# Score products of 32 rows in the retention layer, and the mask of the first cross layer in 64x64 tiles

## The chip, the cores and the metric

The kernel runs as one program on one core of a Trainium2 chip. The metric is the device time of one execution in microseconds; of several runs the median counts. A core has five engines that run side by side, each working through its own instructions in order: TensorE (PE in the profile, its weight loads PEld), VectorE (DVE), ScalarE (ACT), GpSimd (POOL) and SyncE (SP), which here issues the DMA transfers. They wait for each other through semaphores. Matrices lie in SBUF, a memory of 128 partitions; TensorE writes its products to PSUM, whose banks hold 512 numbers of 4 bytes in each partition.

## What is computed

The reference is a decoder of two levels on `x` of 8 batches, 256 rows and 256 columns: retention, cross attention with a mask, a mixture of experts, then self attention, cross attention without a mask and a second mixture of experts. Each part is added to `x`. The change touches the first two parts:

```python
# retention, 16 heads of 16 columns, on the layer norm of x
Q, K, V = heads(x @ Wq), heads(x @ Wk), heads(x @ Wv)
G = swish(x @ Wg + bg)
scores = einsum('bhtd,bhsd->bhts', Q, K) / scale
ret = einsum('bhts,bhsd->bhtd', scores * Dmask, V)      # Dmask: decay, causal
ln = (ret - mu) / sqrt(var + eps) * gamma + beta
x = x + (ln * G) @ Wo + bo
# cross attention on the layer norm of x; mask is 256 x 256, the same for all batches and heads
scores = einsum('bhqd,bhkd->bhqk', q, k) / sqrt(16)
scores = where(mask, -1e9, scores)
x = x + concat(softmax(scores) @ v) @ Wo + bo
```

Numbers are 32-bit floats. Wide products are made of three products of rounded parts, a high one (`hi`) and the rest (`lo`): lo by hi, hi by lo, hi by hi.

## The kernel before

The six layers run one after the other. Within a layer a software pipeline runs over the 8 batches, and the order of each engine's work is written out by hand.

**Retention** (`retention_layer`, the first 231 us of the span). `seq_steps` (L36) runs steps 0 to 8: step 0, a loop over steps 1 to 6, step 7, step 8. In step s the engines do the heads of batch s, the front of batch s+1 (layer norm, transposes hT, projections of Q, K, V and of the gate) and the back of batch s-1 (normalising, gating, output projection), spread over k = 0 to 15. On VectorE each k holds, in this order: the front's piece, one gated score tile `PT` (L413: a score in PSUM times the decay mask `keep`), the back's piece. On TensorE: scores of two heads (each even k, L537), value products (k = 5, 9, 13, and 1 of the next step, L553), the front's piece, the back's piece.

A head has only 16 columns, so the rows of several heads lie together in one group of rows, and the keys are copied with the other heads' rows set to zero. There are `KH` = 4 copies in `KT` (copy e keeps the heads with number e modulo 4) and groups of `ROWS` = 64 rows; a score product contracts 64 rows, and the two heads of a pair lie in rows 0 to 63 and 64 to 127. Copy e is made by ScalarE (`KT_hi`, L451, at the steps `K_HI`) with the column `parity[:, e]` of zeros and ones as its scale, and VectorE makes the rest (`KT_lo`, L367, at the steps `K_LO`). The keys of batch s+1 are made in step s, and the scores of batch s+1 wait for all of them.

The back of a batch: VectorE normalises into `Y` (L387, k = 6), GpSimd multiplies by gamma (L292) and adds beta (L295), VectorE gates it (`Y * 0.5 * swish`, L393, two pieces at k = 9; it is called the gated product below), TensorE transposes Y (L574, k = 11), ScalarE and VectorE split the result (`YT_hi` L468, `YT_lo` L397), TensorE projects it (k = 13), VectorE adds it to x (L403). GpSimd's order in a step is: the front's layer norm, the back's, then gamma and beta, then `q_low` (L299, the low part of the queries).

**First cross layer** (`cross_layer` with `masked=True`, about 232 to 480 us). Sixteen heads are eight pairs p, so there are 64 steps. Each computes the scores twice: turned (`T2`, keys on the partitions, for the exponent on ScalarE, L1688) and straight (`S2`, for the maximum on VectorE, L1577). The products contract at most 50 rows; the two heads kk of a pair lie in rows 0 and 64 and on. T2 and S2 are two PSUM banks each, one bank per head, and there is one of each, so T waits for the exponent of the step before (`s_exp`), and S for the maximum of the step before (`s_max`). In `scores_T` the mask, turned and in bf16 (`masknegT`, 128 x 512), is added in PSUM by a product with the 128 x 128 identity, once per bank (L1817). Between the steps TensorE does other batches' work: values (L1852), projections, transposes. The maximum is turned and split into rows (`MR`), which go through DRAM into the rows 48 and 49 of `Qs`.

SyncE stores K and Q to DRAM and loads them back in stacked form (`k_store`, `k_load` and so on); its order is the loop `for s in range(-3, BATCH)` at L1443.

Of the kernel before, what the change touches and what calls it, by code (L numbers as in the profile page):

```python
# [10 lines left out]
ALU = mybir.AluOpType  # L11
# [127 lines left out]
def retention_layer(nc, name, x, consts, w, next_loads):  # L139
# [1 line left out]

    dh = 16
    HPT = P // dh
    KH = 4
    ROWS = KH * dh
    VROWS = 2 * dh
    PTW = 3 * P
# [5 lines left out]
    NF = len(USES)  # L153
    BACK_STEPS = 15
    ORDER = [8 * tile + hd for tile in range(2) for hd in (0, 4, 2, 6, 1, 5, 3, 7)]
    K_HI, K_LO = (9, 11, 12, 13), (10, 12, 13, 14)

    def emptied(b, j):

# [4 lines left out]
    with ExitStack() as ctx:  # L164
# [13 lines left out]
        Q_all = sb("Q_all", [P, DT, SEQ])  # L178
        K_all = sb("K_all", [P, DT, SEQ])
        keep = sb("keep", [P, PTW])  # L180
        stats = sb("stats", [P, TT, 6])
        mv = sb("mv", [P, TT, 2])
        vareps = sb("vareps", [P, TT])
# [46 lines left out]
        s_pt = sem("pt")  # L230
        s_av = sem("av")
        s_setup = sem("setup")
        s_oe = sem("oevac")
        s_ot = sem("o_transposed")
        s_st2 = sem("stats2")
# [79 lines left out]
        def _(dve):  # L315
# [9 lines left out]
            def front(k, b, par):  # L325
# [36 lines left out]
                if k in K_LO:  # L362

                    e = K_LO.index(k)
                    dve.wait_ge(s_khi, b * KH + (e + 1))
                    hi, lo = (c[:, e, :, :] for c in KT[par])
                    dve.scalar_tensor_tensor(lo, K_all[:, :, :], consts["parity"][:, e:e + 1], hi, ALU.mult, ALU.subtract)\  # L367
                       .then_inc(s_klo, 1)
                if k == 15:

# [4 lines left out]
            def back_part(k, b, par):  # L375
                if k == 3:
                    dve.wait_ge(s_ot, b + 2)
                    for t in range(TT):
                        dve.bn_stats(stats2[:, t, :], BB[:, t * DM:(t + 1) * DM]).then_inc(s_st2, 1)
                    dve.wait_ge(s_st2, b * 2 + 2)  # L380
                    dve.sem_inc(s_tick, 1)
                    for t in range(TT):
                        dve.bn_aggr(mv2[:, t, :], stats2[:, t, :]).then_inc(s_mom2, 1)
                if k == 6:
                    dve.wait_ge(s_rstd2, b + 1)
                    for t in range(TT):
                        dve.tensor_scalar(Y[:, t, :], BB[:, t * DM:(t + 1) * DM], mv2[:, t, 0:1], rstd2[:, t:t + 1],  # L387
                                          ALU.subtract, ALU.mult).then_inc(s_y1, 1)
                if k == 9:
                    dve.wait_ge(s_sw, b + 1)  # L390
                    for t in range(TT):
                        dve.wait_ge(s_y3, b * 2 + t + 1)
                        dve.scalar_tensor_tensor(Y[:, t, :], Y[:, t, :], 0.5, swish2[par][:, t, :], ALU.mult, ALU.mult)\  # L393
                           .then_inc(s_y4, 1)
                if k == 12:
                    dve.wait_ge(s_ya, b + 1)
                    dve.tensor_tensor(YT[1][:, :, :].rearrange("p a b -> p (a b)"), BB[:, :],  # L397
                                      YT[0][:, :, :].rearrange("p a b -> p (a b)"), ALU.subtract).then_inc(s_yl, 1)
                if k == 14:
                    dve.wait_ge(s_out, b + 2)  # L400
                    dve.wait_ge(s_xb, b * 2 + 2)
                    xs = x[:, ds(b * 2, 2), :].rearrange("p a n -> p (a n)")
                    dve.tensor_tensor(xs, BB[:, :], xs, ALU.add).then_inc(s_x, 1)  # L403
# [14 lines left out]
            for k in range(HEADS):  # L418
                if k == 3:
                    dve.wait_ge(s_load, LOADED)  # L420
                    for n in range(5):
                        dve.wait_ge(s_whi, n + 1)
                        dve.tensor_tensor(split[n][1][:, :, :], (raws + [wo])[n][:, :, :], split[n][0][:, :, :], ALU.subtract)\
                           .then_inc(s_wlo, 1)
                front(k, 0, 0)
# [5 lines left out]
        def _(act):  # L431
            def front(k, b, par):
# [15 lines left out]
                if k in K_HI:  # L448
                    e = K_HI.index(k)
                    act.wait_ge(s_fd, emptied(b, 2)[1])  # L450
                    act.activation(KT[par][0][:, e, :, :].rearrange("p a b -> p (a b)"),  # L451
                                   K_all[:, :, :].rearrange("p a b -> p (a b)"), ACT.Copy,
                                   scale=consts["parity"][:, e:e + 1]).then_inc(s_khi, 1)
                if k == 14:
                    act.wait_ge(s_fd, emptied(b, NF - 1)[1])
                    await_ge(act, s_sw, b)
# [820 lines left out]
def cross_layer(nc, name, x, consts, w, raws, masked):  # L1277
# [15 lines left out]
    with ExitStack() as ctx:  # L1293
# [33 lines left out]
        if masked:  # L1327
# [6 lines left out]
            maskneg = sb("maskneg", [P, TT, SEQ])  # L1334
            summed = sb("summed", [P, 2, TT, SEQ])
            masknegT = sb("masknegT", [P, TT, SEQ], BF16)

        k_rows = nc.dram_tensor(f"{name}_k_rows", (DT, 2, HD, PAIRS, SEQ), F32).ap()
        q_rows = nc.dram_tensor(f"{name}_q_rows", (DT, 2, HD, PAIRS, SEQ), F32).ap()
# [47 lines left out]
        def _(sp):  # L1387
# [51 lines left out]
            for n in range(3):  # L1439
                for kk in range(2):  # L1440
                    sp.dma_start(Ks[n][64 * kk + KQ:64 * kk + KM, :, :].bitcast(F32), ones[:, :, :].bitcast(F32))\
                      .then_inc(s_ones, 16)
            for s in range(-3, BATCH):  # L1443
                if real(s + 2):
                    k_load(s + 2)
                if real(s):
# [325 lines left out]
        def _(pe):  # L1772
# [28 lines left out]
            def scores_T(b, p):  # L1801
# [11 lines left out]
                                         Ks[b % 3][r, p, st * P:(st + 1) * P], Qs[b % 3][r, p, :],  # L1813
                                         start=(st == 0 or not masked), stop=not masked, skip_group_check=True)
                if masked:
                    for kk in range(2):
                        last = pe.matmul(T2[:, kk * BANK:(kk + 1) * BANK], ident_bf[:, :], flat(masknegT[:, :, :]),  # L1817
                                         start=False, stop=True, skip_group_check=True)
                last.then_inc(s_T, 1)

            def scores(b, p):
# [736 lines left out]
```

## Time and profile before

| | us |
|---|---|
| median of 3 runs | 1847.13 |
| lowest, highest | 1846.45, 1847.49 |
| profiled execution, its own time | 1849.68 |
| span of the profiled execution | 1847.8 |

The page of the profile gives the busy share of the whole span: PE 85%, PEld 72%, DVE 68%, ACT 51%, POOL 33%. These are averages over six layers with different limits; the two layers at issue are read by stretches. In the rows further below times are microseconds from the start of the span. A row of the order in time gives the start, the busy time, the engine, the line, the operation, what it writes and reads, how many instructions are merged, and in brackets how long the engine had been idle and what ended that.

### The profile page before, as it was taken

The page shows a single profiled execution, that of the slowest core. Times are in us where ns is not written, and L with a number is a line of the kernel's source. Part 1 is how long each engine was busy: PE and PEld are TensorE (multiplying, and loading weights), DVE is VectorE, ACT ScalarE, POOL GpSimd, SP SyncE. Part 2 cuts the span into 40 slices and gives each one's busy share as a digit, 9 for nine tenths or more (in the row PEclk, how much of TensorE's full clock was granted, in tenths as well). Part 3 has the DMA queues.
Part 4 walks back from the last instruction along what each step waited for, and adds up shares of the span by engine and source line. Part 5 has one row for each costly group of instructions (what it writes and reads, how often), then busy time and mean ns, then how long its engine had stood idle before and what let it go on. Part 6 is the DMA issues. An engine that isn't in the chain of part 4 may idle for free. (4 is left out here: it accounts for less than half of the span.)

```text
span 1847.8 us, 37605 instructions
## 1 busy us (share of the span) xinstructions
PE 1576.9 (85%) x13744; PEld 1323.6 (72%) x13744; DVE 1248.8 (68%) x3317; ACT 935.2 (51%) x2256; POOL 608.2 (33%) x812
## 2 busy tenths in 40 slices
PE   4989659998669999937999999967888659999996
PEld 3777545664369999936777778745665349999996
DVE  3899566776479989835555555444766478888885
ACT  2222125554347777724555555542665336666663
POOL 1233132230113223215655665531221113334342
PEclk9999768999879999969999999995999869999998
DMA  4000055551457787830000000006662236667664
GB/s 142 1 1 0 1 124 127 120 112 24 135 188 201 218 228 207 261 84 1 2 1 1 1 2 1 1 20 151 139 135 61 96 110 203 196 185 211 189 199 98
DMA packets 123579, 193.07 MB, mean 104 GB/s; under 512 B 14617, under 2 KB 97241, under 8 KB 120281
## 3 DMA queue, kind: packets, MB, share of 16 engines
q1 hardware_dynamic: 108816, 170.89, 31.3%
q0 software_dynamic: 14592, 19.93, 6.1%
q8 instruction: 104, 1.70, 0.4%
q14 instruction: 67, 0.54, 0.1%
HBM read 154.94 MB, written 37.75 MB: 104 GB/s over the span
## 5 line engine op out<-in xcount | busy, mean ns | idle before, releaser
L976 PE MATMUL e_U<-e_XT_lo,e_WU_hi 128*128 128x256 f32 (+1 forms) x1032 | 298.7, 289 | 2.9 <-DVE e_XT_lo L1205 2.9
L977 PE MATMUL e_U<-e_XT_hi,e_WU_hi 128*128 128x256 f32 (+1 forms) x1032 | 292.7, 284 | 0.0
L978 PE MATMUL e_U<-e_XT_hi,e_WU_lo 128*128 128x256 f32 (+1 forms) x1032 | 292.4, 283 | 0.0
L863 POOL DMA_INDIRECT e_y<-e_YS,e_to_u x76 | 121.3, 1596 | 378.2 <-DVE e_YS L1215 185.3
L976 PEld LDWEIGHTS e_U<-e_XT_lo,e_WU_hi 128*128 128x128 f32 (+1 forms) x1032 | 192.9, 187 | 6.6 <-DVE e_XT_lo L1205 3.6
L977 PEld LDWEIGHTS e_U<-e_XT_hi,e_WU_hi 128*128 128x128 f32 (+1 forms) x1032 | 192.9, 187 | 0.0
L978 PEld LDWEIGHTS e_U<-e_XT_hi,e_WU_lo 128*128 128x128 f32 (+1 forms) x1032 | 192.8, 187 | 0.0
L1197 DVE TENSOR_TENSOR e_WU_lo<-e_WU,e_WU_hi 128x512 fp32r<-128x512 f32 (+1 forms) x258 | 172.2, 668 | 14.5
L2254 ACT ACTIVATE a_PR<-a_S,a_negmax 128x128 f32<-128x128 f32 (+1 forms) x256 | 105.8, 425 | 138.1 <-DVE a_negmax L2186 107.6
L1688 ACT ACTIVATE x_PT<-x_T 128x1024 f32<-128x1024 f32 x128 | 130.8, 1022 | 74.7 <-PE x_T L1817 49.2
L1029 ACT ACTIVATE e_WU_hi<-e_WU 128x512 fp32r<-128x512 f32 (+1 forms) x258 | 155.5, 603 | 0.0
L994 PE MATMUL e_Y<-e_WD_hi,e_H_lo 128*128 128x256 f32 x516 | 147.9, 287 | 1.0 <-DVE e_H_lo L1245 1.0
L995 PE MATMUL e_Y<-e_WD_hi,e_H_hi 128*128 128x256 f32 x516 | 145.8, 283 | 0.0
L996 PE MATMUL e_Y<-e_WD_lo,e_H_hi 128*128 128x256 f32 x516 | 144.7, 280 | 0.0
L2102 POOL TENSOR_TENSOR a_PR<-a_PR,a_rinv 128x128 f32<-128x128 f32 (+1 forms) x256 | 122.7, 506 | 61.9 <-DVE a_rinv L2190 61.9
L1577 DVE CUSTOM_DVE_ANT_0 x_summed<-x_S,x_maskneg 128x256 f32<-128x256 f32 x256 | 93.2, 420 | 40.4 <-PE x_S L1833 39.6
L2185 DVE TENSOR_REDUCE a_negmax<-a_S 128x1 f32<-128x128 f32 x128 | 35.9, 280 | 124.1 <-PE a_S L2366 124.1
L1245 DVE TENSOR_TENSOR e_H_lo<-e_HT,e_H_hi 128x256 fp32r<-128x256 f32 (+1 forms) x258 | 107.4, 416 | 2.9 <-ACT e_H_hi L1059 2.9
L1200 DVE TENSOR_TENSOR e_WD_lo<-e_WD,e_WD_hi 128x256 fp32r<-128x256 f32 (+1 forms) x258 | 107.6, 417 | 0.0
L1059 ACT ACTIVATE e_H_hi<-e_HT 128x256 fp32r<-128x256 f32 (+1 forms) x258 | 105.1, 407 | 3.4 <-DVE e_HT L1241 1.7
L1030 ACT ACTIVATE e_WD_hi<-e_WD 128x256 fp32r<-128x256 f32 (+1 forms) x258 | 104.8, 406 | 0.0
L1054 ACT ACTIVATE e_HT<-e_U 128x256 f32<-128x256 f32 x138 | 52.7, 382 | 101.1 <-PE e_U L978 101.1
(380 smaller groups left out, 4496.2 us busy)
## 6 DMA issues: line engine op xcount, KB each, us to landing
e_WU<-in_L_ffn_w SPq DMA_DIRECT2D x30, 1024.0 KB, 8.2
e_WU<-in_L_ffn_up_proj SPq DMA_DIRECT2D x23, 704.0 KB, 4.3
e_WU<-in_L_ffn_gate_proj SPq DMA_DIRECT2D x23, 704.0 KB, 5.7
e_WD<-in_L_ffn_w SPq DMA_DIRECT2D x15, 1024.0 KB, 12.8
e_WD<-in_L_ffn_down_proj SPq DMA_DIRECT2D x23, 640.0 KB, 7.6
x_k_rows<-x_K SPq DMA_DIRECT2D x16, 512.0 KB, 2.9
x_Ks<-x_k_rows SPq DMA_DIRECT2D x32, 256.0 KB, 4.3
x_q_rows<-x_Q SPq DMA_DIRECT2D x16, 512.0 KB, 2.9
```

The source lines that it names most:

```text
L863: pool.indirect_dma_start(out=y_rows, out_offset=where, in_=YS[n][:, t, :], in_offset=None, compute_op=ALU.add).then_inc(s_ys[n], 16)
L976: pe.matmul(o, hi, XT_lo[n][:, kk, :], start=(kk == 0), stop=False)
L977: pe.matmul(o, hi, XT_hi[n][:, kk, :], start=False, stop=False)
L978: last = pe.matmul(o, lo, XT_hi[n][:, kk, :], start=False, stop=(kk == DT - 1))
L994: pe.matmul(o, lo, WD_hi[0:size, m, :], start=(m == 0 and t == 0), stop=False, skip_group_check=True)
L995: pe.matmul(o, hi, WD_hi[0:size, m, :], start=False, stop=False, skip_group_check=True)
L996: last = pe.matmul(o, hi, WD_lo[0:size, m, :], start=False, stop=(m == NM - 1), skip_group_check=True)
L1029: act.activation(WU_hi[:, :, c:c + size], WU[n][:, :, c:c + size], ACT.Copy).then_inc(s_wuh, 1)
L1197: dve.tensor_tensor(WU_lo[:, :, c:c + size], WU[n][:, :, c:c + size], WU_hi[:, :, c:c + size], ALU.subtract).then_inc(s_wul, 1)
L1200: dve.tensor_tensor(WD_lo[0:size, m, :], WD[n][0:size, m, :], WD_hi[0:size, m, :], ALU.subtract).then_inc(s_wdl, 1)
L1688: act.activation(PT[n % RING][:, :, :, :].rearrange("p k t s -> p (k t s)"), T2[:, :], ACT.Exp, scale=SC)\
L2102: pool.tensor_tensor(p_, p_, rinv[:, n % RS, t:t + 1].broadcast_to([P, P * (t + 1)]), ALU.mult)\
```

## The change

Three things are done. First, `KH` is 2 and so `ROWS` is 32: two copies of the keys, by the parity of the head, and score products that contract 32 rows; the two heads of a pair lie in the groups 0 and 64 or 32 and 96. `K_HI` and `K_LO` have two entries each. The scale of a copy is the new tile `side`, the sum of columns e and e+2 of `parity`, made once by VectorE ahead of the split of the weights. Second, the gated product of VectorE moves from k = 9 to k = 10. Third, the mask of the first cross layer is added by four products of 64 x 64 weights with 512 columns: the diagonal quarters of the identity take `masknegT` into bank 0, the other two take `masknegT_swapped`, whose halves of partitions are exchanged, into bank 1. The swapped copy is made by two DMAs that SyncE issues at s = -1, and TensorE waits for them ahead of the first of these products.

```diff
--- before.py
+++ after.py
@@ -141,7 +141,7 @@
 
     dh = 16
     HPT = P // dh
-    KH = 4
+    KH = 2
     ROWS = KH * dh
     VROWS = 2 * dh
     PTW = 3 * P
@@ -153,7 +153,7 @@
     NF = len(USES)
     BACK_STEPS = 15
     ORDER = [8 * tile + hd for tile in range(2) for hd in (0, 4, 2, 6, 1, 5, 3, 7)]
-    K_HI, K_LO = (9, 11, 12, 13), (10, 12, 13, 14)
+    K_HI, K_LO = (9, 11), (10, 12)
 
     def emptied(b, j):
 
@@ -178,6 +178,7 @@
         Q_all = sb("Q_all", [P, DT, SEQ])
         K_all = sb("K_all", [P, DT, SEQ])
         keep = sb("keep", [P, PTW])
+        side = sb("side", [P, KH])
         stats = sb("stats", [P, TT, 6])
         mv = sb("mv", [P, TT, 2])
         vareps = sb("vareps", [P, TT])
@@ -230,6 +231,7 @@
         s_pt = sem("pt")
         s_av = sem("av")
         s_setup = sem("setup")
+        s_side = sem("side")
         s_oe = sem("oevac")
         s_ot = sem("o_transposed")
         s_st2 = sem("stats2")
@@ -364,7 +366,7 @@
                     e = K_LO.index(k)
                     dve.wait_ge(s_khi, b * KH + (e + 1))
                     hi, lo = (c[:, e, :, :] for c in KT[par])
-                    dve.scalar_tensor_tensor(lo, K_all[:, :, :], consts["parity"][:, e:e + 1], hi, ALU.mult, ALU.subtract)\
+                    dve.scalar_tensor_tensor(lo, K_all[:, :, :], side[:, e:e + 1], hi, ALU.mult, ALU.subtract)\
                        .then_inc(s_klo, 1)
                 if k == 15:
 
@@ -386,7 +388,7 @@
                     for t in range(TT):
                         dve.tensor_scalar(Y[:, t, :], BB[:, t * DM:(t + 1) * DM], mv2[:, t, 0:1], rstd2[:, t:t + 1],
                                           ALU.subtract, ALU.mult).then_inc(s_y1, 1)
-                if k == 9:
+                if k == 10:
                     dve.wait_ge(s_sw, b + 1)
                     for t in range(TT):
                         dve.wait_ge(s_y3, b * 2 + t + 1)
@@ -418,6 +420,9 @@
             for k in range(HEADS):
                 if k == 3:
                     dve.wait_ge(s_load, LOADED)
+                    dve.tensor_tensor(side[:, :], consts["parity"][:, 0:KH], consts["parity"][:, KH:2 * KH], ALU.add)\
+                       .then_inc(s_side, 1)
+                    dve.wait_ge(s_side, 1)
                     for n in range(5):
                         dve.wait_ge(s_whi, n + 1)
                         dve.tensor_tensor(split[n][1][:, :, :], (raws + [wo])[n][:, :, :], split[n][0][:, :, :], ALU.subtract)\
@@ -450,7 +455,7 @@
                     act.wait_ge(s_fd, emptied(b, 2)[1])
                     act.activation(KT[par][0][:, e, :, :].rearrange("p a b -> p (a b)"),
                                    K_all[:, :, :].rearrange("p a b -> p (a b)"), ACT.Copy,
-                                   scale=consts["parity"][:, e:e + 1]).then_inc(s_khi, 1)
+                                   scale=side[:, e:e + 1]).then_inc(s_khi, 1)
                 if k == 14:
                     act.wait_ge(s_fd, emptied(b, NF - 1)[1])
                     await_ge(act, s_sw, b)
@@ -1334,6 +1339,8 @@
             maskneg = sb("maskneg", [P, TT, SEQ])
             summed = sb("summed", [P, 2, TT, SEQ])
             masknegT = sb("masknegT", [P, TT, SEQ], BF16)
+            masknegT_swapped = sb("masknegT_swapped", [P, TT, SEQ], BF16)
+            s_swapped = sem("mask_T_swapped")
 
         k_rows = nc.dram_tensor(f"{name}_k_rows", (DT, 2, HD, PAIRS, SEQ), F32).ap()
         q_rows = nc.dram_tensor(f"{name}_q_rows", (DT, 2, HD, PAIRS, SEQ), F32).ap()
@@ -1441,6 +1448,11 @@
                     sp.dma_start(Ks[n][64 * kk + KQ:64 * kk + KM, :, :].bitcast(F32), ones[:, :, :].bitcast(F32))\
                       .then_inc(s_ones, 16)
             for s in range(-3, BATCH):
+                if s == -1 and masked:
+                    sp.wait_ge(s_maskn, 2)
+                    for h in range(2):
+                        sp.dma_start(masknegT_swapped[64 * (1 - h):64 * (2 - h), :, :], masknegT[64 * h:64 * (h + 1), :, :])\
+                          .then_inc(s_swapped, 16)
                 if real(s + 2):
                     k_load(s + 2)
                 if real(s):
@@ -1813,9 +1825,13 @@
                                          Ks[b % 3][r, p, st * P:(st + 1) * P], Qs[b % 3][r, p, :],
                                          start=(st == 0 or not masked), stop=not masked, skip_group_check=True)
                 if masked:
-                    for kk in range(2):
-                        last = pe.matmul(T2[:, kk * BANK:(kk + 1) * BANK], ident_bf[:, :], flat(masknegT[:, :, :]),
-                                         start=False, stop=True, skip_group_check=True)
+                    if n == 0:
+                        pe.wait_ge(s_swapped, 32)
+                    for kk, turned in enumerate((masknegT, masknegT_swapped)):
+                        for h in range(2):
+                            r = 64 * (h if kk == 0 else 1 - h)
+                            last = pe.matmul(T2[64 * h:64 * (h + 1), kk * BANK:(kk + 1) * BANK], ident_bf[r:r + 64, r:r + 64],
+                                             flat(turned[r:r + 64, :, :]), start=False, stop=True, skip_group_check=True)
                 last.then_inc(s_T, 1)
 
             def scores(b, p):
```

What the change moves, by the two kernels' own orders. On VectorE in the loop of the retention layer, the second step of the loop's body around the gated product (Y from Y and swish), before:

```order
L357 TENSOR_TENSOR ret_K_all<-ret_FB,ret_kdec 128x512
L411 REGISTER_ALU
L413 TENSOR_TENSOR ret_PT0<-ret_SCO0,ret_keep 128x384
L411 REGISTER_ALU
L413 TENSOR_TENSOR ret_PT1<-ret_SCO1,ret_keep 128x384
L392 REGISTER_ALU
L393 SCALAR_TENSOR_TENSOR ret_Y<-ret_Y,ret_swish2_1 128x256 x2
L365 REGISTER_ALU
L367 SCALAR_TENSOR_TENSOR ret_KT1_lo<-ret_K_all,parity,ret_KT1_hi 128x512
L411 REGISTER_ALU
L413 TENSOR_TENSOR ret_PT2<-ret_SCO2,ret_keep 128x384
```

The same place after; PT0 to PT2 are the tiles of k = 8, 9 and 10:

```order
L359 TENSOR_TENSOR ret_K_all<-ret_FB,ret_kdec 128x512
L413 REGISTER_ALU
L415 TENSOR_TENSOR ret_PT0<-ret_SCO0,ret_keep 128x384
L413 REGISTER_ALU
L415 TENSOR_TENSOR ret_PT1<-ret_SCO1,ret_keep 128x384
L369 SCALAR_TENSOR_TENSOR ret_KT1_lo<-ret_K_all,ret_side,ret_KT1_hi 128x512
L413 REGISTER_ALU
L415 TENSOR_TENSOR ret_PT2<-ret_SCO2,ret_keep 128x384
L394 REGISTER_ALU
L395 SCALAR_TENSOR_TENSOR ret_Y<-ret_Y,ret_swish2_1 128x256 x2
```

The first low part of the keys and the tile of k = 10 now stand ahead of the gated product.

On VectorE again, the end of the same step, before:

```order
L397 TENSOR_TENSOR ret_YT_lo<-ret_BB,ret_YT_hi 128x512
L349 REGISTER_ALU
L360 TENSOR_TENSOR ret_gate<-ret_FB,ret_bg 128x512
L365 REGISTER_ALU
L367 SCALAR_TENSOR_TENSOR ret_KT1_lo<-ret_K_all,parity,ret_KT1_hi 128x512
L411 REGISTER_ALU
L413 TENSOR_TENSOR ret_PT5<-ret_SCO1,ret_keep 128x384
L365 REGISTER_ALU
L367 SCALAR_TENSOR_TENSOR ret_KT1_lo<-ret_K_all,parity,ret_KT1_hi 128x512
L411 REGISTER_ALU
L413 TENSOR_TENSOR ret_PT6<-ret_SCO2,ret_keep 128x384
```

And after:

```order
L399 TENSOR_TENSOR ret_YT_lo<-ret_BB,ret_YT_hi 128x512
L351 REGISTER_ALU
L362 TENSOR_TENSOR ret_gate<-ret_FB,ret_bg 128x512
L413 REGISTER_ALU
L415 TENSOR_TENSOR ret_PT5<-ret_SCO1,ret_keep 128x384
L413 REGISTER_ALU
L415 TENSOR_TENSOR ret_PT6<-ret_SCO2,ret_keep 128x384
```

The two low parts of k = 13 and 14 are gone.

On SyncE in the first cross layer, where the loads of the second batch's keys (Ks1) begin, after; before, the row of the swapped mask is not there and the rest is the same:

```order
L1399 DMA x0_context0<-in_ctxT 128x2x256
L1417 DMA x0_k_rows<-x0_K2 128x4x256
L1454 DMA x0_masknegT_swapped<-x0_masknegT 64x512 x2
L1426 DMA x0_Ks1<-x0_k_rows 16x2048
L1427 DMA x0_Ks1<-x0_k_rows 32x2048
```

The two transfers of the swapped mask stand between the store of the second batch's keys and their loads.

## Rows read from the trace of the kernel before

**Rows 1.** Busy time in two stretches: length, PE, PEld, DVE, ACT, POOL, clock, DMA

```profile
110.95:125.45 14.50, 14.50 (x157) 12.47 (x157) 12.97 (x22) 5.04 (x9) 4.67 (x6) 1.00 0.00 0
286.00:471.00 185.00, 175.29 (x1514) 103.07 (x1514) 121.59 (x552) 100.68 (x138) 35.81 (x42) 1.00 0.41 92
```

**Rows 2.** Order in time, TensorE, a batch of the retention loop

```profile
105.38 0.86 PE L553 MATMUL ret_O<-ret_PT,ret_V 128*32 128x256 f32 x16 [1.46 <-DVE ret_PT L413]
...
119.19 0.66 PE L574 MATMUL ret_BB<-ident,ret_Y 128*128 128x128 f32 x4
...
127.80 0.86 PE L553 MATMUL ret_O<-ret_PT,ret_V 128*32 128x256 f32 x16 [1.45 <-DVE ret_PT L413]
```

**Rows 3.** Order in time, VectorE, the same batch

```profile
116.94 2.19 DVE L393 SCALAR_TENSOR_TENSOR ret_Y<-ret_Y,ret_swish 128x256 f32<-128x256 f32 x2
...
124.58 0.74 DVE L367 SCALAR_TENSOR_TENSOR ret_KT_lo<-ret_K_all,parity,ret_KT_hi 128x512 fp32r<-128x512 f32 x1
125.53 0.56 DVE L413 TENSOR_TENSOR ret_PT<-ret_SCO,ret_keep 128x384 f32<-128x384 f32 x1 [0.21 <-PE ret_SCO L537]
...
132.65 0.66 DVE L347 TENSOR_TENSOR ret_hT_lo<-ret_FB,ret_hT_hi 128x512 fp32r<-128x512 f32 x1
```

**Rows 4.** Order in time, GpSimd, the same batch

```profile
117.38 1.47 POOL L299 TENSOR_TENSOR ret_QT_lo<-ret_Q_all,ret_QT_hi 128x512 fp32r<-128x512 f32 x1
```

**Rows 5.** Line view, gated product: ns shortest/median/longest, first and last start

```profile
L393 DVE SCALAR_TENSOR_TENSOR ret_Y<-ret_Y,ret_swish x16: 411/823/1510, 71.8 to 224.1; 128x256 f32<-128x256 f32 x16
```

**Rows 6.** Order in time, TensorE, start of retention, its first step, its step 7

```profile
38.40 0.58 PE L537 MATMUL ret_SCO<-ret_QT_lo,ret_KT_hi 64*128 64x256 f32 x2 [2.20 <-DVE ret_KT_lo L367]
...
58.85 0.39 PE L537 MATMUL ret_SCO<-ret_QT_lo,ret_KT_hi 64*128 64x256 f32 x2 [1.02 <-DVE ret_KT_lo L367]
...
206.10 1.12 PE L574 MATMUL ret_BB<-ident,ret_Y 128*128 128x128 f32 x4 [0.88 <-DVE ret_Y L393]
```

**Rows 7.** Weight loads of one line each, 32 rows (self attention) and 64 rows

```profile
L2361 PEld LDWEIGHTS a_S<-a_KT,a_QT x1024: 181/185/187, 842.4 to 1208.4; 32*128 32x128 f32 x171
...
L537 PEld LDWEIGHTS ret_SCO<-ret_QT_lo,ret_KT_hi x256: 182/184/330, 38.4 to 213.1; 64*128 64x128 f32 x128
```

**Rows 8.** Order in time, TensorE, mask and S of two steps of the cross layer

```profile
342.43 0.60 PE L1817 MATMUL x_T<-x_masknegT,ident_bf 128*128 128x512 bf16 x2
342.97 0.50 PE L1833 MATMUL x_S<-x_Ks,x_Qs 48*128 48x256 f32 x4
...
345.21 0.50 PE L1833 MATMUL x_S<-x_Ks,x_Qs 48*128 48x256 f32 x4
```

**Rows 9.** Order in time, TensorE, the first four value products of a step

```profile
345.65 0.42 PE L1852 MATMUL x_O<-x_PT,x_V 128*32 128x256 f32 x4
```

**Rows 10.** Products of one line each: value products, mask

```profile
L1852 PE MATMUL x_O<-x_PT,x_V x1024: 379/379/637, 293.2 to 1449.1; 128*32 128x256 f32 x171
...
L1817 PE MATMUL x_T<-x_masknegT,ident_bf x128: 379/389/634, 286.6 to 470.6; 128*128 128x512 bf16 x128
```

**Rows 11.** Order in time, weight loads, self attention

```profile
901.39 0.20 PEld L2389 LDWEIGHTS a_O<-a_PT,a_V 128*64 128x64 f32 x4 [0.17 <-issue]
```

**Rows 12.** Order in time, VectorE, end of a maximum in the cross layer

```profile
345.03 0.08 DVE L1577 DVE_READ_ACCUMULATOR2_ANT x_NM<- 128x1 f32 x1
```

**Rows 13.** Order in time, VectorE and TensorE, the query projection in step 7

```profile
330.67 0.69 DVE L1588 TENSOR_TENSOR x_hT_lo<-x_FB,x_hT_hi 128x512 fp32r<-128x512 f32 x1 [2.22 <-ACT x_hT_hi L1716]
...
331.51 0.35 PE L80 MATMUL x_FB<-x_hT_lo,x_wq_hi 128*128 128x256 f32 x1
```

**Rows 14.** Order in time, SyncE's DMA issues (SPq) around s = -1

```profile
258.09 0.39 SPq L1410 DMA_DIRECT2D x_k_rows<-x_K  x1
264.46 0.33 SPq L1419 DMA_DIRECT2D x_Ks<-x_k_rows  x1
```

**Rows 15.** Busy time, a stretch of lower clock, and the batch around it

```profile
82.71:86.13 3.42, 3.40 (x31) 2.44 (x32) 3.00 (x9) 0.60 (x1) 1.18 (x3) 0.50 0.00 0
...
82.71:105.38 22.67, 21.20 (x233) 17.42 (x233) 20.49 (x42) 6.27 (x11) 7.45 (x11) 0.92 0.01 1
```

## Prediction

> **What bounds the kernel now.** I read the busy time of the two stretches that the change touches, then the order of time on each engine there. From 286 to 471 us (first cross layer) TensorE is busy 175.3 of 185 us, VectorE 121.6 and ScalarE 100.7: TensorE sets the time unless a chain through the others ends last [rows 1]. In the retention layer the batch repeats every 22.42 us (value products at 105.38 and 127.80 [rows 2]), and no engine is the bound alone. From 110.95 to 125.45 TensorE is busy 14.50 of 14.50 us [rows 1]: this half begins with the query projection behind hT_lo and ends in the score products of the last two heads. Then VectorE takes over: the gated scores PT at 125.53, which waited 0.21 us for those products, start an unbroken row of work up to hT_lo at 132.65 [rows 3], while TensorE waits 1.46 us for PT before the value products [rows 2]. So a batch is a TensorE half and then a VectorE half. The rest of the kernel is not touched.
>
> **Retention: two copies of the keys fewer.** Per batch two KT_lo (0.74 us each) leave VectorE and two KT_hi leave ScalarE. In the six looped batches the last KT_lo at 124.58 lies in the TensorE half, and VectorE even waits after it [rows 3]; taking it away lengthens that wait. Gain 0; the cover is the 14.50 us of gapless TensorE work. It is paid where scores wait for KT_lo: 2.20 us at 38.40 and 1.02 us at 58.85, once each [rows 6]. At 58.85 one KT_lo less is -0.68 (0.74 less the overlap of neighbours). At 38.40 scores come earlier by up to 1.3, but the next batch's statistics stand behind swish, which waits for a tanh of the same gate; I take -0.5. The new sum `side` with its self-wait stands ahead of the weight splits, on the way to the first product: two small VectorE operations' worth, 0.1 to 0.4; I take 0.2. Together about -1.0, between 0 and -2.
>
> **Retention: products of 32 rows.** Products with 32 rows exist in the self attention: their weight loads take 185 ns, those with 64 rows here 184 ns [rows 7]. The pairs of heads still lie in two different row groups. Cost 0; the bound of a lower clock is a rival below.
>
> **Retention: the gated product one step later.** Now it follows KT_lo 0 and PT 10 instead of going ahead of them (the order above). Today its two pieces take 2.19 us from 116.94 [rows 3] though 0.41 each is the shortest [rows 5], because GpSimd runs the shift of Y and then q_low (117.38, 1.47 us) at the same time [rows 4]. They end at 119.13, and the transposes of Y start at 119.19, right behind the value projection [rows 2]: no slack at all. After the change KT_lo 0, also with two SBUF inputs, stands in that place. It ends at about 118.0 and holds q_low off till then; q_low ends at 119.2 to 119.5, PT 10 runs beside it (118.0 to 118.5), and the product, now against q_low, gets through at 119.5 and 119.8. That is 0.67 us later than today. Behind it in TensorE's queue stand the transposes of Y, scores 12 and 13, the gate projection, the output projection and scores 14 and 15, which end the TensorE half; VectorE has slack but can only start PT 14 behind them. So 0.67 for each of six looped batches: +4.0. In the step without a front the transposes already wait 0.88 us for the product [rows 6]; one PT ahead of it adds 0.45. Bounds: 0 per batch if VectorE wins against q_low (KT_lo 0.68, PT 0.48, two products 0.8 make 118.9, before 119.13), and 1.0 if q_low runs its full 1.47 us after 118.03. I take 0.67, since GpSimd, once running, made VectorE wait in the row of today. Retention in all: -1.0 + 4.0 + 0.45 = **+3.5**, from -1 to +6.
>
> **Cross layer: the mask.** Per step (64 of them) TensorE does T, the mask, S. The mask takes 0.54 us, 342.43 to 342.97 [rows 8], for two 128-row passes of 512 columns; a single pass adds 0.21 (0.60 for both [rows 8] against 0.39 for one [rows 10]). The change asks for four quarter tiles at once, so one pass in time. Tiles beside each other do run together: four value products on four column strips end within 0.42 us [rows 9], where one alone takes 0.38 [rows 10]. Weight loads of 64 columns cost 0.05 each in the self attention [rows 11]; with four of them, part hidden, the saving is 0.15 to 0.21 per step; I take 0.18. First the row, now the rule: the Trainium skill, "TensorE: Matmul & The Clock Gate", section Measured speedup vs the span model, lets packed tiles of different rows and columns cost about 4 ns each beyond one; by that it would be 0.20 per step, and no run here shows such a pack.
>
> Not every step keeps it. Where VectorE's maximum ends as the mask does, nothing is kept: at 345.03 the last read of the maximum runs, 0.08 us, and S starts at 345.21 [rows 8, 12]; this holds for steps 3 and 4 of a batch. In step 7 the query projection at 331.51 starts behind hT_lo (330.67, 0.69 us) and not behind the mask [rows 13]; step 0 waits for the exponent, which on ScalarE stands behind Q high, but its chain starts earlier by some 0.15. Steps 1, 2, 5 and 6 keep 0.18. A steady batch (1 to 4) so keeps 4 x 0.18 + 0.02 + 0.15 = 0.9, four of them 3.6; batch 0 keeps 1.1 and batches 5 and 6, without parts of the front work, 1.2 each; the last one, without any, 8 x 0.18 = 1.4. Sum **-8.5**, from -5.5 (0.15, nothing in steps 0 and 7) to -11.5 (all 64 steps).
>
> The swapped copy of the mask costs two DMA issues on SP's queue ahead of the load of the next keys. SP issues at 258.09 and then nothing until 264.46 [rows 14]; the mask is due there, and two issues of 0.4 us end in that idle time. TensorE's wait for them comes at 286, long after. Cost 0; were the mask written only after 264, keys would be later by 0.8, which the 20 us to their use covers.
>
> **Sum.** -8.5 + 3.5 = -5.0. The profiled execution took 1849.68 us (span 1847.8, so 1.9 around it); it becomes 1844.7. The runs' median is 1847.13, 2.5 lower; the same difference gives **1842.1, forecast 1842.0**, own range 1839 to 1845.
>
> **Rivals.**
> *The move costs nothing, or retention gains.* VectorE wins the port, y_turn is not late, and perhaps q_low no longer slows both products. For it: without the clash the new order ends at 118.9. Against it: 2.19 us for the two today. Then -8.5 - 1 to -2: 1837 (1833 to 1839). Were VectorE the bound through the whole batch, two KT_lo (1.33 us of progress) in six batches would give -8 more; the 14.50 us of gapless TensorE speak against that.
>
> *The mask's gain is swallowed.* Loop T, mask, exponent, T shrinks too, but if VectorE's or ScalarE's chain ends last in nearly all steps, as in steps 3, 4 and 7, some 2 us stay: 1847.1 - 2 + 3.5 = 1848, within 1846 to 1849. Against it: TensorE is busy 175.3 of 185 us [rows 1].
>
> *Tiles of one bank take turns: slower.* The two diagonal tiles lie in different row groups and write one bank; the other two write the other bank. If the second of a bank has to wait for the first, the order makes three passes in a row, 3 x 0.21 + 0.12 = 0.75 in place of 0.54: +0.21 in 64 steps is +13.5, with retention 1864. It decides from a mask of 0.48 us on: above that the saving in the steps that keep it is less than the 3.5 us. For it: in the rows of today, products of different row groups (T, S, scores) always go to different banks, so nothing shows that they share one. Against it: the four column strips of one value product write one bank together in 0.42 us [rows 9]. Beside this stands the Trainium skill, "TensorEngine Tiling (Array Packing)", section Gotcha 1: PSUM Pressure, by which different row tiles cannot access one bank at the same time; by it the time would be this rival's, and no row here can show it.
>
> *Fewer rows lower TensorE's clock.* The granted clock fell to 0.50 (1.2 of 2.4 GHz) from 82.71 to 86.13, behind a wait of TensorE [rows 15]. There it cost 0.25 us of the batch (22.67 [rows 15] against 22.42), as it lay by the VectorE half. If the score products of 32 rows brought such a stretch into the TensorE half of every looped batch, half of 3.42 us is lost each time: 6 x 1.7 = +10, so 1852. For it: TensorE's weights fill half as much of the array. Against it: nothing in the clock's row of 14.50 us at 1.00 [rows 1] is near an edge that I can see.
>
> **How the numbers follow.** Forecast 52%; move free or retention gains 20%; mask gain swallowed 10%; clock 8%; taking turns 10%. The range has to leave out the turns (10%), the upper half of the clock's case and the lower end of the second: 1833 to 1852. A measurement here tells about 0.2% (3.7 us) from no change, so faster means under 1843.4: seven tenths of the forecast's 52 (36) and the 20, 55 to 56 in all; slower (over 1850.8): the turns 10 and three quarters of the clock's 8, so 16; the rest 29.
>
> **What would show it.** In the profile after: mask to S 0.33 to 0.39 us in place of 0.54; S behind the maximum in steps 3 and 4 at unchanged times; steady cross batches shorter by 0.9. In retention: the product ends 0.6 to 0.7 after the value projection's end, the transposes of Y wait for it, and the batch takes 23.1 us instead of 22.42; q_low starts after KT_lo. Wrong it is if the four tiles start more than 0.2 apart, if the transposes of Y still start without a wait, or if the granted clock falls within the TensorE half.

## The result and the profile after

The changed kernel takes 1867.78 us (median of 4 runs, 1859.91 to 1873.92) against 1846.79 for the kernel before (the three runs above and a fourth, 1842.32): its ratio to before is 1.010, interval 1.008 to 1.012. The forecast was 1842 in a range of 1833 to 1852, so the change went the other way. The rival that named the cause, a lower clock of TensorE, was put at 1852 and 8%.

The profiled execution is the fastest of the four, 1859.91 us with a span of 1858.0. The two layers that the change touches went opposite ways. First the busy time by stretches of the kernel before (stretch, length, busy time and instructions of PE, PEld, DVE, ACT, POOL, granted clock, DMA): retention, then the first cross layer from its first T to the same point after its last step.

```profile
0.00:231.00 231.00, 177.30 (x1856) 145.71 (x1856) 166.31 (x337) 54.08 (x94) 62.21 (x92) 0.93 0.10 29
...
285.87:473.00 187.13, 176.35 (x1531) 103.62 (x1530) 121.59 (x552) 101.70 (x138) 35.81 (x42) 1.00 0.40 91
```

The same of the changed kernel. The second to fourth lines are two batches of the retention loop, from one set of value products to the next, and a stretch inside the second:

```profile
0.00:231.00 231.00, 182.85 (x1780) 149.28 (x1780) 145.94 (x306) 43.06 (x76) 57.54 (x86) 0.82 0.09 29
59.07:84.31 25.24, 22.19 (x232) 17.94 (x233) 18.63 (x40) 5.05 (x9) 7.74 (x11) 0.86 0.00 1
84.31:110.60 26.29, 23.64 (x233) 19.53 (x233) 18.71 (x40) 5.05 (x9) 7.74 (x11) 0.81 0.00 1
84.79:95.03 10.24, 10.24 (x76) 8.22 (x70) 6.12 (x17) 1.20 (x2) 3.21 (x6) 0.50 0.00 1
...
308.75:487.00 178.25, 164.47 (x1659) 103.54 (x1658) 120.74 (x552) 101.41 (x139) 35.84 (x42) 1.00 0.42 96
```

The cross layer is 8.9 us shorter (8.5 was forecast), but begins at 308.75 instead of 285.87. At 487.00 the changed kernel is 14.0 us behind; the rest, which the change does not touch, took 1371.0 us in this execution and 1374.8 in the one before, so this profile shows less than the loss of the median. A retention batch takes 25.0 to 27.2 us where it took 22.4 to 22.7, at a granted clock of 0.75 to 0.86 on average. The fourth line shows where: for 10.24 us TensorE stands at 0.50 (1.2 of 2.4 GHz) and is busy for every bit of it. In the kernel before, such a stretch at this place ended after 3.42 us [rows 15] and came in two of the six looped batches and at the loop's end; now every batch has 6.8 to 13.7 us of it.

The order in time of TensorE at the start of that stretch (start, busy time, line, operation, bracket: idle time before and what ended it):

```profile
84.31 1.10 PE L558 MATMUL ret_O<-ret_PT,ret_V 128*32 128x256 f32 x16 [1.96 <-DVE ret_PT L415]
85.34 0.58 PE L542 MATMUL ret_SCO<-ret_QT_lo,ret_KT_hi 32*128 32x256 f32 x2
...
91.61 0.58 PE L80 MATMUL ret_FB<-ret_hT_lo,ret_wq_hi 128*128 128x256 f32 x1
92.00 0.42 PE L81 MATMUL ret_FB<-ret_hT_hi,ret_wq_lo 128*128 128x256 f32 x1
```

TensorE waits 1.96 us for PT (before: 1.46, [rows 2]), works on, and falls to the lower level 0.5 us later. A first product of 128x256 takes 0.58 us there and 0.39 at full clock. Scores, value products and the query projection all run slow until 95.03. So TensorE, busy all along, sets the pace already ahead of the query projection: from the value products to it 7.30 us pass (84.31 to 91.61), in the kernel before 5.57 (105.38 to 110.95). The slow rest of the projection then lies in the half of the batch in which nothing but TensorE counts.

### The profile page after: what moved, and what is told of

It is laid out like the page before. It is cut to its first block and busy times, and to the rows that moved or that the text cites. A ratio compares the mean times of both kernels' runs of the same rounds, so it can differ in the third digit from the quotient of the medians.

```text
span 1858.0 us, 37808 instructions
## 1 busy us (share of the span) xinstructions
PE 1576.0 (85%) x13872; PEld 1331.0 (72%) x13872; DVE 1235.3 (66%) x3302; ACT 925.5 (50%) x2240; POOL 607.8 (33%) x812
```

## Experiments

Ratios are to the kernel before in runs on the same chip, with a 95% interval. The 231 us of the last column are the retention layer of the kernel before; in the slower kernels they end within it.

| kernel | what differs from the kernel before | ratio | clock, first 231 us |
|---|---|---|---|
| changed kernel | all three parts | 1.0100 (1.0077 to 1.0122) | 0.82 |
| e1 | mask alone | 0.9970 (0.9952 to 0.9987) | 0.93 |
| e2 | 32 rows alone, four copies | 1.0118 (1.0088 to 1.0148) | 0.84 |
| e3 | two copies and 32 rows | 1.0090 (1.0062 to 1.0118) | 0.83 |
| e4 | gated product at k = 10 alone | 1.0024 (1.0007 to 1.0042) | 0.93 |
| e5 | two copies, 64 rows | 1.0016 (1.0001 to 1.0032) | 0.91 |
| e6 | 32 rows, always at rows 0 and 64 | 1.0091 (1.0067 to 1.0115) | 0.83 |
| e7 | changed kernel, wait filled with products of 128 rows | 0.9990 (0.9971 to 1.0009) | 0.94 |
| e8 | mask, wait filled | 0.9939 (0.9918 to 0.9960) | 0.96 |
| e9 | all but the gated product's move, wait filled | 0.9963 (0.9944 to 0.9982) | 0.94 |
| e10 | as e7, the fill of 32 rows | 1.0086 (1.0061 to 1.0111) | 0.88 |

### The three parts apart

**e1, the mask alone**: the third part of the diff in the kernel before.

> The kernel before with the mask change alone (four 64x64 products, the swapped copy of the mask). Theory (the mask saves as predicted, all the loss lies in the retention layer): the first cross layer is 8.9 us shorter as in the profile after, retention unchanged; 9 us below before, ratio 0.995. Rival (the mask part also costs something outside its steps, by the clock after it): no gain or a loss, ratio 1.000 to 1.005.

Measured: 1842.54 us, ratio 0.997 (0.9952 to 0.9987), 2 to 9 us; the middle is less than the 8.9 us of the changed kernel's trace. Retention is as before (clock 0.93). The expected 0.995 lies just below the interval: the gain is there, but part of it may be given back. In this trace the first step begins at 284.33 with the clock still low until 293.11; before, it rose 1.6 us into the layer. From its first to its last T the layer here takes 177.7 us, against 184.1 in the kernel before and 175.1 in the changed kernel. So what the start of the layer costs varies between executions.

**e2, 32 rows alone.** One line and the constant:

```diff
-    ROWS = KH * dh
+    ROWS = 2 * dh
...
-                            tile, r, e = hd // HPT, ROWS * ((hd % HPT) // KH), hd % KH
+                            tile, r, e = hd // HPT, ROWS * ((hd % HPT) // 2), hd % KH
```

> The kernel before with one change: the score products of the retention layer contract only the 32 rows of the head's own group, with the four copies of the keys, the order of VectorE and the mask as before. Theory R (fewer rows at work in the array let the granted clock fall): half-clock stretches come into every batch, granted clock of the first 231 us near 0.82 instead of 0.93, batches 25 to 27 us instead of 22.4, the kernel 18 to 27 us slower, ratio 1.010 to 1.015. Theory G (the later gated product opens a gap and that lowers the clock): no change, ratio 1.000.

Measured: 1868.2 us, ratio 1.012. Nothing is moved, no copy is dropped, the products are as many and as wide, and yet the whole loss is there. Two batches of this kernel, one behind the other, and the slow stretch inside the first:

```profile
59.38:85.01 25.63, 24.17 (x232) 20.04 (x232) 20.55 (x42) 6.27 (x11) 7.44 (x11) 0.80 0.01 1
60.02:70.26 10.24, 10.24 (x76) 8.37 (x70) 6.26 (x16) 1.23 (x3) 3.21 (x6) 0.50 0.01 2
85.01:107.41 22.40, 19.93 (x233) 16.41 (x233) 20.33 (x42) 6.27 (x11) 7.44 (x11) 1.00 0.01 1
```

The second batch, at full clock, takes 22.40 us, as in the kernel before. So products of 32 rows cost nothing in themselves; the first batch is 3.2 us longer by its clock alone. The rows that are left out hold zeros in the keys and added nothing to any score, and yet the clock falls more often without them. What decides from batch to batch was not found: one of the six looped batches here stays at full clock, with the same products.

**e3, two copies and 32 rows**, gated product and mask as before.

> The two copies of the keys and products of 32 rows, but the gated product left at k = 9 and the old mask. Theory R (rows): retention stays slow, clock near 0.82, the kernel 14 to 22 us above before, ratio 1.008 to 1.012. Theory G (gated product): retention as before or 1 to 2 us better, ratio 0.999 to 1.000.

Measured: 1865.75 us, ratio 1.009, clock 0.83. With the gated product where it was, the clock falls all the same.

**e4, the gated product alone.**

```diff
-                if k == 9:
+                if k == 10:
                     dve.wait_ge(s_sw, b + 1)
```

> The kernel before with the gated product at k = 10 and nothing else. Theory R (rows): clock of retention stays near 0.93, and only the 0.67 us per batch of the prediction is paid, +4 to +5 us, ratio 1.002 to 1.003. Theory G (the wait of TensorE for the gated product lowers the clock): batches of 25 us and more, +14 to +23 us, ratio 1.008 to 1.013.

Measured: 1852.13 us, ratio 1.0024: +4.4 us, with the clock at 0.93. Batches at full clock take 23.01 us instead of 22.42, and TensorE waits for the product:

```profile
82.97:105.98 23.01, 19.97 (x232) 16.43 (x232) 19.81 (x42) 6.28 (x11) 7.71 (x11) 1.00 0.01 1
```

```profile
97.36 0.66 PE L574 MATMUL ret_BB<-ident,ret_Y 128*128 128x128 f32 x4 [0.59 <-DVE ret_Y L393]
```

So the loss of about 20 us is the rows, the move of the product is a small loss, the mask a gain. The ratios of the three parts (e1, e3, e4) multiply to 1.008, within the interval of the changed kernel.

### What about 32 rows lowers the clock

Products of 32 rows come with other things: fewer copies (in the changed kernel), and four groups of rows in place of two, so that the next pair of heads can run beside this one. In the changed kernel it does: the second pair starts 0.35 us behind the first, and scores of four heads overlap at 107.73.

```profile
107.38 0.38 PE L542 MATMUL ret_SCO<-ret_QT_lo,ret_KT_hi 32*128 32x256 f32 x2
107.60 0.28 PE L542 MATMUL ret_SCO<-ret_QT_hi,ret_KT_lo 32*128 32x256 f32 x2
107.72 0.28 PE L542 MATMUL ret_SCO<-ret_QT_hi,ret_KT_hi 32*128 32x256 f32 x2
107.73 0.38 PE L542 MATMUL ret_SCO<-ret_QT_lo,ret_KT_hi 32*128 32x256 f32 x4
```

TensorE is then done earlier and waits longer (1.96 instead of 1.46 us). e2 already speaks against this as the cause: there the second pair starts 0.87 us behind (104.18, 105.05), as in the kernel before, and the wait is 1.46 us. Two kernels part these things by their construction.

**e5, two copies, 64 rows**; **e6, 32 rows in two groups only** (the first two cuts are e5 against e3, the last is e6 against e2):

```diff
-    ROWS = KH * dh
+    ROWS = 4 * dh
...
-                            tile, r, e = hd // HPT, ROWS * ((hd % HPT) // KH), hd % KH
+                            tile, r, e = hd // HPT, ROWS * ((hd % HPT) // 4), hd % KH
...
-                            tile, r, e = hd // HPT, ROWS * ((hd % HPT) // 2), hd % KH
+                            tile, r, e = hd // HPT, 2 * ROWS * ((hd % HPT) // 4), hd % 2
```

> Two copies of the keys (two KT_hi and two KT_lo fewer per batch, gated product at k = 9, old mask), but score products that contract 64 rows as in the kernel before, so that each adds up the scores of two heads (the parting of these heads is left out). Theory R (the number of rows at work sets the clock): retention back at a granted clock of 0.93, batches of 22.4 us, the kernel 0 to 2 us below before, ratio 0.999 to 1.000. Rival C (fewer copies, a VectorE that finishes earlier, lower the clock): stays slow, ratio 1.007 to 1.012.

Measured: 1850.62 us, ratio 1.0016, clock 0.91. With 64 rows the big loss is gone, so fewer copies are not its cause. Nor are they a gain per batch:

```profile
83.70:106.13 22.43, 19.72 (x233) 16.30 (x233) 19.02 (x40) 5.05 (x9) 7.48 (x11) 1.00 0.00 1
```

VectorE has 19.02 us of work instead of 20.32 and the batch takes 22.43. The small loss against the expected ratio (1.0016, not 0.999 to 1.000) fits two stretches of 6.8 us at half clock in this trace, at 41.7 and 130.5, which the kernel before does not have, but what brings them was not tried.

> Four copies as before, products of 32 rows that lie always in the groups at rows 0 and 64, so that two pairs of heads in a row never lie beside each other in the array (heads 2 and 3 of each four are left out, 0 and 1 are taken twice). Theory R (rows): slow as with 32 rows in four groups, clock of retention 0.82 to 0.85, ratio 1.009 to 1.015. Rival O (with four groups the next pair runs beside this one, TensorE is done earlier and its wait for PT grows from 1.45 to 1.96 us, and that lowers the clock): back at 0.93, ratio 1.000.

Measured: 1868.11 us, ratio 1.009, clock 0.83. A batch, and the value products that begin the next one:

```profile
61.14:86.78 25.64, 24.18 (x232) 19.77 (x233) 20.72 (x42) 6.26 (x11) 7.45 (x11) 0.80 0.01 1
```

```profile
86.78 0.86 PE L553 MATMUL ret_O<-ret_PT,ret_V 128*32 128x256 f32 x16 [1.46 <-DVE ret_PT L413]
```

TensorE's wait ahead of the value products is 1.46 us, as before, and the clock is as low as in e2. So the overlap of pairs and the longer wait are not needed; the number of rows is.

### Is the wait needed too

In the looped batches of the changed kernel TensorE's low stretches begin 0.3 to 1.8 us behind its wait for PT. **e7** puts products whose result is not used into that wait; **e8** does the same in the mask-only kernel:

```diff
+            def fill(b):
+                pe.wait_ge(s_fd, emptied(b, NF - 1)[1])
+                for n in range(10):
+                    pe.matmul(FB[:, 0:SEQ], wq[0][:, 0, 0:P], wq[0][:, 0, :], start=True, stop=True)
...
                     if k == 1 and back:
+                        fill(s - 1)
                         av(s - 1, g - 5, k + HEADS - 5, 1 - par)
```

> The changed kernel with ten products of 128 rows and 256 columns (1.2 us at full clock, their result is not used) put into TensorE's wait ahead of the value products of k = 1. Theory W (the clock falls because of this wait together with the products of fewer rows around it): with the wait filled the half-clock stretches go or get rarer, granted clock of retention 0.90 or more, the kernel at 0.997 to 1.003 of before. Rival (the products of 32 rows alone do it, wherever the waits are): still 0.82 to 0.85, and the fill is slower at half clock, ratio 1.010 to 1.018.

Measured: 1847.28 us, ratio 0.999; the clock of the loop is 1.00 in all its batches. One of them, and the wait in it:

```profile
83.38:106.43 23.05, 20.83 (x243) 17.26 (x243) 18.49 (x40) 5.05 (x9) 7.74 (x11) 1.00 0.01 2
```

```profile
104.39 1.46 PE L567 MATMUL ret_FB<-ret_wq_hi 128*128 128x256 f32 x10
106.43 0.86 PE L558 MATMUL ret_O<-ret_PT,ret_V 128*32 128x256 f32 x16 [0.57 <-DVE ret_PT L415]
```

Useless work makes the changed kernel 20 us faster: the idle time was free, and filling it keeps the clock up. Now the batch takes 23.05 us, which is 22.42 and the 0.6 us of the gated product.

**e10** makes the same fill of 32 rows:

```diff
-                    pe.matmul(FB[:, 0:SEQ], wq[0][:, 0, 0:P], wq[0][:, 0, :], start=True, stop=True)
+                    pe.matmul(FB[:, 0:SEQ], wq[0][0:32, 0, 0:P], wq[0][0:32, 0, :], start=True, stop=True)
```

> The changed kernel with the same ten products in TensorE's wait, but of 32 rows instead of 128; their time at full clock is the same. Theory R (it is the rows at work that count, a wait filled with few rows stays too little): the clock of retention stays at 0.80 to 0.87, ratio 1.005 to 1.013. Rival W (only the idle time of TensorE counts): clock as with 128 rows, batches of 23.0 us, ratio 0.997 to 1.001.

Measured: 1864.05 us, ratio 1.0086. The fill is about as long (1.40 us) and the idle time nearly the same (0.73), but the clock falls:

```profile
133.66:159.96 26.30, 24.89 (x242) 20.81 (x243) 18.68 (x40) 5.05 (x9) 7.73 (x11) 0.81 0.00 0
```

```profile
131.53 1.40 PE L567 MATMUL ret_FB<-ret_wq_hi 32*128 32x256 f32 x10
133.66 0.86 PE L558 MATMUL ret_O<-ret_PT,ret_V 128*32 128x256 f32 x16 [0.73 <-DVE ret_PT L415]
```

So it is not idle time alone that lowers the clock; the rows of the products in the wait count, as those of the products around it do (e2). (Two batches of e10, up to 107, stayed at full clock with 23.0 us; in e7 all did.)

### Versions that beat both

> The kernel before with the mask change and the same ten products in TensorE's wait of 1.45 us. Theory W: the few half-clock stretches in the looped batches (0.25 us each) go, the stretch in steps 7 and 8 begins later; 1 to 3 us better than the mask alone, ratio 0.994 to 0.997. Rival: the fill only delays the value products where the clock is low anyway, 0 to 3 us worse than the mask alone, ratio 0.997 to 0.999.

Measured: 1839.09 us, ratio 0.994 (0.9918 to 0.9960), better than both kernels and at the good end of what was expected. All looped batches stand at full clock and about 22.4 us, and the value products no longer wait:

```profile
106.08:128.52 22.44, 21.39 (x242) 17.71 (x242) 20.34 (x42) 6.27 (x11) 7.47 (x11) 1.00 0.00 0
```

Against the mask alone (0.997) the intervals overlap, so that the fill adds to it is likely but not shown.

> Two copies, products of 32 rows, mask change and the ten 128-row products in TensorE's wait, with the gated product at k = 9. Theory (the loss of the changed kernel is the clock plus 0.6 us per batch for the gated product): batches of 22.4 us at a clock near 1.00 in the loop instead of 23.0, 4 us below the changed kernel with the same fill, ratio to before 0.993 to 0.996. Rival (without the later gated product the clock falls again): batches of 25 us, ratio 1.003 to 1.010.

Measured: 1841.97 us, ratio 0.996 (0.9944 to 0.9982). Batches are back at 22.4 us (one of 23.67, with a short half-clock stretch):

```profile
83.80:106.22 22.42, 20.78 (x242) 17.21 (x242) 19.02 (x40) 5.05 (x9) 7.47 (x11) 1.00 0.01 2
```

At full clock the move of the product so costs 0.6 us per batch (23.05 in e7, 22.42 here). That two copies with a fill are better than four is not shown.

## The prediction, point by point

**The step that failed: "Cost 0" for products of 32 rows.** It was argued from weight loads of 185 and 184 ns [rows 7], and as to the duration of a product it holds: e2 has a batch of 22.40 us at full clock. But the cost lies in the clock, not in the products: with these products alone (e2) the kernel is about 22 us slower. The prediction's own sign of being wrong, a clock that falls within the TensorE half, came true.

The clock's rival was named with the right mechanism and a wrong size. Its price took one stretch of 3.42 us in the TensorE half of every looped batch and half of it as lost, 1.7 us per batch. Stretches of 6.8, 10.2 and 13.7 us came; they cost 2.0 to 2.2, 3.3 and 4.1 us of a batch (25.05 to 27.15 us against 23.0 at full clock in e4 and e7), so a third of a stretch and not a half, but of stretches two to four times as long. From the first to the last set of value products at k = 1 (59.07 to 237.90, before 60.31 to 215.34) the layer is 23.8 us longer. The six looped batches have 20.2 of it (59.07 to 214.19, before 60.31 to 195.24): six times 0.6 is the gated product, and 16.6 the clock, in place of 10.

Its chance of 8% rested on a row of 14.50 us at clock 1.00, in which nothing "is near an edge that I can see". That row is of one batch. The trace told otherwise: a batch in three already had a stretch at 0.50 behind the same wait [rows 15], and the change took rows from the products on both sides of that wait.

**Right, and measured.** The gated product: 0.67 us per batch forecast, 0.59 to 0.63 found (e4, e7). TensorE, VectorE and GpSimd in the changed kernel:

```profile
101.95 0.66 PE L579 MATMUL ret_BB<-ident,ret_Y 128*128 128x128 f32 x4 [0.68 <-DVE ret_Y L395]
```

```profile
99.03 1.08 DVE L369 SCALAR_TENSOR_TENSOR ret_KT_lo<-ret_K_all,ret_side,ret_KT_hi 128x512 fp32r<-128x512 f32 x1
...
100.50 1.40 DVE L395 SCALAR_TENSOR_TENSOR ret_Y<-ret_Y,ret_swish 128x256 f32<-128x256 f32 x2
```

```profile
99.51 1.77 POOL L301 TENSOR_TENSOR ret_QT_lo<-ret_Q_all,ret_QT_hi 128x512 fp32r<-128x512 f32 x1
```

TensorE waits 0.68 us for the product. KT_lo took 1.08 instead of 0.74 us, q_low 1.77 instead of 1.47 [rows 4], the two products 1.40. They end 2.87 us after KT_lo's start, and 2.86 was forecast (116.94 to 119.8). One sign did not come: q_low's row starts 0.60 us before KT_lo's ends, and not behind it. The Trainium skill, "SBUF — State Buffer", section Who interferes with whom, has a VectorE operation with two inputs from SBUF contend with a GpSimd operation that reads SBUF. The stretched rows agree, but no run here moved q_low away, so this cause stays argued. The fewer copies: gain 0 per batch forecast, 22.43 against 22.42 in e5. The start: -1.0 forecast; the first value products of step 1 came at 59.07 instead of 60.31, in spite of a low clock from 37 to 47.

**The mask.** Per step 0.18 us forecast, 0.20 found: in most steps 0.34 us from mask to S instead of 0.54 [rows 8], and all four tiles start within 0.01 us (the third and fourth are the second line's two):

```profile
338.74 0.40 PE L1833 MATMUL x_T<-x_masknegT,ident_bf 64*64 64x512 bf16 x2
338.75 0.40 PE L1833 MATMUL x_T<-x_masknegT_swapped,ident_bf 64*64 64x512 bf16 x2
339.08 0.50 PE L1849 MATMUL x_S<-x_Ks,x_Qs 48*128 48x256 f32 x4
...
341.48 0.50 PE L1849 MATMUL x_S<-x_Ks,x_Qs 48*128 48x256 f32 x4 [0.26 <-DVE x_NM L1589]
...
352.32 0.36 PE L80 MATMUL x_FB<-x_hT_lo,x_wq_hi 128*128 128x256 f32 x1 [0.30 <-DVE x_hT_lo L1600]
```

Had the two tiles of a bank taken turns, the time would be at least the 0.54 of two passes. So tiles of two row groups do work into one bank at once, and the slower rival is out. The rule cited beside it (the Trainium skill, "TensorEngine Tiling (Array Packing)", section Gotcha 1: PSUM Pressure) does not hold for these tiles, which write different partitions of the bank. The last two lines are the steps that keep nothing: in step 4 S now waits 0.26 us for the maximum, and in step 7 the query projection waits 0.30 instead of 0.10. Step 3, forecast like step 4 to keep nothing, keeps 0.17, of which step 4 gives 0.12 back. A steady batch is 1.0 us shorter (T of step 0 at 353.92 and 377.88, so 23.96; before 333.10 and 358.06), 0.9 was forecast; the layer 8.9, 8.5 was forecast. The two DMAs of the swapped mask are issued from 282.29 on, in SyncE's idle time; the loads of the keys follow 6.4 us behind the store of the second batch, as before [rows 14].

**The sum.** Without the clock the prediction's terms give -8.5 + 3.5; e7, where the clock is kept up, has both parts and a ratio of 0.999 (0.9971 to 1.0009), -5 to +2 us. Its interval just takes in the sum's -5.0, and its middle is 3 us short of it. In e7's trace the first cross layer begins at the lower clock, until 297.07, and falls once more from 430.19 to 433.60; from its first to its last T it is 4.9 us shorter than before and not 8.9.

## What to carry to other kernels

Before an edit that makes products use fewer rows, look for stretches at half clock in the whole trace, and not in one batch: here two of six batches already fell to 1.2 GHz behind a wait of TensorE, and in the changed kernel all of them did. Price such a rival with longer stretches than those at hand; here they grew from 3.4 to between 6.8 and 13.7 us and cost a third of their length. Where TensorE waits anyway, products of 128 rows that go nowhere kept the clock up in this kernel at no cost; products of 32 rows did not. An edit that only makes a shorter engine shorter still (two copies fewer on VectorE and ScalarE) gives nothing in the half of a batch in which another engine is the bound.

## What the runs showed of the hardware

- The granted clock of TensorE depended on how many rows its products use: with the same instructions, 32 rows instead of 64 brought the first 231 us from 0.93 to 0.84 (e2), and a fill of 128 rows in a wait of 1.96 us kept the loop at 1.00 where one of 32 rows did not (e7, e10). No wait of TensorE in the looped batches was longer than that.
- With four groups of 32 rows, score products of two successive pairs of heads ran beside each other without any change of their order (107.60 to 107.73 in the changed kernel, with two copies of the keys); in e2, with four copies, they did not.
- Four 64x64 tiles with 512 columns, two in each of two banks, take 0.34 us together, up to the start of the next product; two passes of 128x128 took 0.54.
